# Two attentions with keys on partitions in one structure: turned scores one round later, causal mask added in place by VectorE

### Which function is being tuned?

```python
# layer 0, cross attention (name a_att in the kernel)
attn = jnp.einsum('bhqd,bhkd->bhqk', q, k) * scale
attn = jnp.clip(attn, -CLAMP, CLAMP)                      # CLAMP = 10000
attn = jax.nn.softmax(attn, axis=-1)
attn = jnp.where(jnp.any(jnp.isnan(attn)), 1.0 / Nkv, attn)
x = jnp.einsum('bhqk,bhkd->bqhd', attn, v).reshape(B, Nq, Cq)
return x @ Wo + bo
...
# layer 1, self attention (name dt in the kernel)
scores = jnp.einsum("bhqd,bhkd->bhqk", q, k) / jnp.sqrt(jnp.float32(HD))
scores = jnp.where(causal, scores, -jnp.inf)
attn = jax.nn.softmax(scores, axis=-1)
o = jnp.einsum('bhqk,bhkd->bhqd', attn, v).transpose(0, 2, 1, 3).reshape(b, s, L)
x = x + o @ w_up
```

### What was edited?

Both attentions become calls of one function. Turned scores of two groups are mixed with scores of the other two in both, but of batches one round older than before in the first attention. Heads and the final product follow up to two rounds later. In the second attention the causal mask goes onto the turned scores by a VectorE addition in PSUM (a transposed mask is loaded for it), no longer by matmul; the scores for the maximum keep their matmul. High parts and the spreading of the maximum move from VectorE to ScalarE there, and two reductions over 512 columns become one over 1024. The tile `outs` has one buffer, not two.

```diff
@@ GpSimd, both attentions: new body of a round @@
+def body(b, v):
+    u = v % 2
+    if has(b):
+        if clamp:
+            pool.wait_ge(s_place[v], (b - v) * 16 + 64)
+        else:
+            low_parts(b, v)
+            pool.wait_ge(s_low, b + 1)
+        wait(pool, s_second, b - 1)
+        for part in range(2):
+            i = pool.tensor_tensor(kd[u][part]..., ks[v][part]..., headsel..., ALU.mult)
+        i.then_inc(s_kd, 1)
+        wait(pool, s_first, b + 1)
+        for part in range(2):
+            i = pool.tensor_tensor(qd[u][part]..., qs[v][part]..., headsel..., ALU.mult)
+        i.then_inc(s_qd, 1)
+    if has(b - 2):
+        wait(pool, s_pv, b - 3)
+        pool.tensor_copy(vh[u][:, :, 0:8], V...).then_inc(s_vprep, 1)
@@ TensorE: scores; turned scores of the second attention lose their mask matmuls @@
+        if not clamp and has(t):
+            for g in groups:
+                pe.matmul(bank[g % 2][:], ident16[:], causal16[:]..., start=True, stop=False)
         for qp, kp in ((0, 0), (0, 1), (1, 0)):
...
-                        for g in range(NG):
-                            pe.matmul(turned_b[g][:], causal16[:, 0, :],
-                                      ident16[:].unsqueeze(1).broadcast_to([P, HG, P]), start=True, stop=False)
@@ TensorE: new body of a round (left out at the end: 16 products with the values) @@
+if has(t):
+    pe.wait_ge(s_kd, t + 1)
+    wait(pe, s_max, 2 * t)
+if has(t - 2):
+    wait(pe, s_expB, t - 2)
+if has(t) or has(t - 2):
+    score_phase(t, v, (0, 1), t - 2, (v - 2) % 4, (2, 3)).then_inc(s_first, 1)
+if has(t - 2):
+    pe.wait_ge(s_inA, t - 1)
+    pe.wait_ge(s_mrow, t - 1)
+    shift(u, (0, 1)).then_inc(s_shA, 1)
+if has(t - 4):
+    pe.wait_ge(s_outs, t - 3)
+    for g in range(NG):
+        i = pe.transpose(out_b[:, g * P:(g + 1) * P], outs[:, g * P:(g + 1) * P], ident[:])
+    i.then_inc(s_back, 1)
+if has(t - 1):
+    pe.wait_ge(s_mz, mz_steps * t)
+    wait(pe, s_out, t - 5)
+    pe.transpose(side_b[:, 0:P], mz[1 - u][:], ident[:]).then_inc(s_mt, 1)
+if has(t):
+    pe.wait_ge(s_max, 2 * t + 1)
+if has(t - 1):
+    pe.wait_ge(s_qd, t)
+    wait(pe, s_expA, t - 1)
+if has(t) or has(t - 1):
+    score_phase(t, v, (2, 3), t - 1, (v - 1) % 4, (0, 1)).then_inc(s_second, 1)
+if has(t - 4):
+    pe.wait_ge(s_heads, t - 3)
+    pe.transpose(out_b[:, 0:P], heads[u][:], ident[:]).then_inc(s_ht, 1)
+if has(t - 5):
+    pe.wait_ge(s_headT, t - 4)
...
+    pe.matmul(side_b[:, P:P + D], headT[1 - u][:], wo[:], start=True, stop=True).then_inc(s_y, 1)
+if has(t - 2):
+    pe.wait_ge(s_inB, t - 1)
+    shift(u, (2, 3)).then_inc(s_shB, 1)
+if has(t - 3):
+    pe.wait_ge(s_vprep, t - 2)
+    pe.wait_ge(s_expB, t - 2)
+    wait(pe, s_headT, t - 3)
...
@@ VectorE: new body of a round (left out: recip and heads of t - 4 in the middle, at the end mz of t and the residual of t - 5) @@
+if has(t):
+    dve.wait_ge(s_first, t + 1)
+    row_max(t, u, 0).then_inc(s_max, 1)
+if has(t - 2):
+    dve.wait_ge(s_first, t + 1)
+    in_place(1).then_inc(s_inB, 1)
...
+if has(t):
+    dve.wait_ge(s_second, t + 1)
+    row_max(t, u, 1).then_inc(s_max, 1)
+if has(t - 1):
+    dve.wait_ge(s_second, t + 1)
+    in_place(0).then_inc(s_inA, 1)
...
+def in_place(half):
+    both = banks[0:nk, 2 + 2 * half:4 + 2 * half, :]
+    if clamp:
+        return dve.tensor_scalar(both, both, limit[0:nk, 0:1], limit[0:nk, 1:2], ALU.min, ALU.max)
+    both = both.rearrange("p b (h q) -> p (b h) q", h=HG)
+    return dve.tensor_tensor(both, both, causalT[:].unsqueeze(1).broadcast_to([P, 2 * HG, P]), ALU.add)
@@ ScalarE: new body of a round (left out: four copies scaled by maxsel into mrow) @@
+if has(t - 2):
+    act.wait_ge(s_shA, t - 1)
+    wait(act, s_pv, t - 3)
+    exps(u, 0).then_inc(s_expA, 1)
+if has(t - 1):
+    act.wait_ge(s_mt, t)
+    wait(act, s_shB, t - 2)
...
+if has(t - 4):
+    act.wait_ge(s_ht, t - 3)
+    wait(act, s_y, t - 5)
+    act.activation(headT[u][:], out_b[:, 0:P], ACT.Copy).then_inc(s_headT, 1)
+if has(t - 2):
+    act.wait_ge(s_shB, t - 1)
+    exps(u, 1).then_inc(s_expB, 1)
+if not clamp and has(t + 2):
+    high_parts(t + 2, (v + 2) % 4)
+if has(t - 3):
+    act.wait_ge(s_pv, t - 2)
+    wait(act, s_back, t - 3)
+    act.activation(outs[:], out_b[:], ACT.Copy).then_inc(s_outs, 1)
@@ the calls @@
-        attend_clipped("a_att", own, Q, K, V, sums, small["a_wo"])
+        attend_both_ways("a_att", own, Q, K, V, NKV, small["a_wo"], X, sums)
...
-        attend_turned("dt", own, QT, KT, V, small["d_up8"], Z)
+        attend_both_ways("dt", own, QT, KT, V, P, small["d_up8"], Z)
```

More of the change, by code:

```diff
@@ L141, in build @@
         causal = sb("causal", [P, P])
+        causalT = sb("causalT", [P, P])
         causal16 = sb("causal16", [P, HG, P], BF16)
@@ L386, in attend_clipped @@
             probT = [f32(f"probT{i}", [nk, NG, HG * P]) for i in range(2)]
-            outs = [f32(f"outs{i}", [P, NG * P]) for i in range(2)]
-            recip = [f32(f"recip{i}", [P, H]) for i in range(2)]
+            outs = f32("outs", [P, NG * P])
+            recip = f32("recip", [P, H])
             heads = [f32(f"heads{i}", [P, P]) for i in range(2)]
             headT = [f32(f"headT{i}", [P, P]) for i in range(2)]
-            odd = f32("odd", [P, 2 * NQ])
-            anyodd = f32("anyodd", [P, 1])
-            limit = f32("limit", [P, 2])
+            if clamp:
+                odd = f32("odd", [P, 2 * NQ])
+                anyodd = f32("anyodd", [P, 1])
+                limit = f32("limit", [P, 2])
             out_b, side_b = bank[6], bank[7]
@@ L397, in attend_clipped @@
             s_place = [sem(f"{tag}_batch_placed{i}") for i in range(4)]
+            s_cast = sem(tag + "_qk_high")
+            s_low = sem(tag + "_qk_low")
             s_kd = sem(tag + "_keys_spread")
@@ L404, in attend_clipped @@
             s_limit = sem(tag + "_limit_ready")
-            s_first = sem(tag + "_first_scores")
-            s_second = sem(tag + "_second_scores")
+            s_first = sem(tag + "_first_phase")
+            s_second = sem(tag + "_second_phase")
             s_max = sem(tag + "_rowmax")
-            s_mz = sem(tag + "_rowmax_clipped")
+            s_mz = sem(tag + "_rowmax_ready")
             s_mt = sem(tag + "_rowmax_turned")
             s_mrow = sem(tag + "_rowmax_spread")
-            s_clip = sem(tag + "_clipped")
-            s_shifted = sem(tag + "_shifted")
-            s_exp = sem(tag + "_exp")
+            s_inA = sem(tag + "_in_place_a")
+            s_inB = sem(tag + "_in_place_b")
+            s_shA = sem(tag + "_shifted_a")
+            s_shB = sem(tag + "_shifted_b")
+            s_expA = sem(tag + "_exp_a")
+            s_expB = sem(tag + "_exp_b")
             s_pv = sem(tag + "_pv")
@@ L422, in attend_clipped, with over_rounds @@
             s_out = sem(tag + "_out_done")
+            mz_steps = 1 if clamp else 2
             def has(b):
                 return not isinstance(b, int) or 0 <= b < NB
[L427 to L430, removed]
+            def over_rounds(eng, body, last=NB + 5):
+                for t in range(8):
+                    body(t, t % 4)
+                with stepped(eng, 8, NB - 4, 4) as t:
                     for k in range(4):
                         body(t + k, k)
-                for t in range(NB - 4, NB + 3):
+                for t in range(NB - 4, last):
                     body(t, t % 4)
@@ L439, in attend_clipped, with _, place @@
             with nc.Block() as block:
[L440 to L451, removed]
+                if clamp:
+                    @block.sync
+                    def _(sp):
+                        def place(b, v):
+                            wait(sp, s_first, b - 1)
+                            for to, part in ((qs, Q), (ks, K)):
+                                for k in range(2):
+                                    sp.dma_start(to[v][k][:], part[k][:, bass.ds(b * P, P)]).then_inc(s_place[v], 16)
+                        for b in range(4):
+                            place(b, b)
+                        with stepped(sp, 4, NB, 4) as b:
+                            for k in range(4):
+                                place(b + k, k)
                 @block.gpsimd
@@ L463, in _ @@
                     i.then_inc(s_clear, 1)
[L465 to L486, removed]
+                    def low_parts(b, v):
+                        pool.wait_ge(s_cast, b + 1)
+                        keep_low(pool, ks[v][1][:], K[:, bass.ds(b * P, P)], ks[v][0][:])
+                        keep_low(pool, qs[v][1][:], Q[:, bass.ds(b * P, P)], qs[v][0][:]).then_inc(s_low, 1)
@@ L488, in _ @@
+                    over_rounds(pool, body, NB + 2)
                 @block.tensor
                 def _(pe):
-                    pe.wait_ge(s_odd, 2)
-                    pe.matmul(side_b[:, 0:1], ones[:], anyodd[:], start=True, stop=True).then_inc(s_oddsum, 1)
+                    if clamp:
+                        pe.wait_ge(s_odd, 2)
```

(87 more changed lines are left out.)

290 lines of the change are left out of this document (28 added, 262 removed).

### Where does the old version spend its time?

How to read it: one execution, slowest core, us unless ns; L and a number is a source line. 1 busy time by engine, 2 the same in 40 slices (tenths; PEclk the granted TensorE clock), 3 DMA queues, 4 the chain that set the end, 5 groups by cost and what they waited for, 6 DMA issues and landing times. The chain is left out here.

```text
span 2287.7 us, 41367 instructions
## 1 busy us (share of the span) xinstructions
PE 1916.9 (84%) x12403; PEld 1515.3 (66%) x12434; DVE 1548.5 (68%) x3185; ACT 1029.2 (45%) x2602; POOL 1149.6 (50%) x1146
## 2 busy tenths in 40 slices
PE   4677777347999999996699999997579996389998
PEld 3445444236888888884599999997345553378886
DVE  5666666776777777777666666666556665567776
ACT  2333334123555555553466565663223442245554
POOL 4544342225666666764233333333567674176664
PEclk9666666558999999998799999999789998589999
DMA  5100000005555555541000000000000000032222
GB/s 116 43 25 28 23 28 10 5 14 138 142 144 136 136 142 142 143 129 37 4 4 3 3 3 3 3 3 1 0 1 1 0 0 1 6 94 79 79 65 69
DMA packets 99837, 114.58 MB, mean 50 GB/s; under 512 B 18432, under 2 KB 55360, under 8 KB 99744
## 3 DMA queue, kind: packets, MB, share of 16 engines
q1 hardware_dynamic: 93744, 110.89, 18.3%
q10 hardware_dynamic: 6000, 2.57, 0.5%
HBM read 101.76 MB, written 3.28 MB: 46 GB/s over the span
## 5 line engine op out<-in xcount | busy, mean ns | idle before, releaser
L76 POOL TENSOR_TENSOR b_moe_hid_low<-b_moe_hid,b_moe_hid_high 128x512 fp32r<-128x512 f32 x256 | 331.7, 1296 | 168.8 <-ACT b_moe_hid_high L1206 167.2
L1212 ACT ACTIVATE bank<-bank 128x512 f32<-128x512 f32 x384 | 223.5, 582 | 369.9 <-PE bank L83 369.8
L1746 POOL TENSOR_TENSOR c_prob<-c_prob,c_recip 128x480 f32<-128x480 f32 x128 | 126.4, 988 | 306.2 <-DVE c_recip L1897 306.2
L1855 ACT ACTIVATE c_prob<-bank,c_shift 128x120 f32<-128x120 f32 x512 | 178.0, 360 | 180.3 <-DVE c_shift L1889 180.3
L1237 DVE TENSOR_TENSOR b_moe_gu<-bank,XC 128x512 f32<-128x512 f32 x256 | 176.8, 691 | 109.4 <-PE bank L83 108.3
L76 POOL TENSOR_TENSOR e_moe_hid_low<-e_moe_hid,e_moe_hid_high 128x512 fp32r<-128x512 f32 x128 | 165.8, 1296 | 83.8 <-ACT e_moe_hid_high L1206 83.0
L71 DVE CAST c_ts_high<-bank 128x480 fp32r<-128x480 f32 x128 | 84.9, 664 | 163.5 <-PE bank L1777 163.5
L1242 DVE TENSOR_TENSOR b_moe_hid<-bank,b_moe_gu 128x512 f32<-128x512 f32 x256 | 177.0, 691 | 8.7
L1206 ACT ACTIVATE b_moe_hid_high<-b_moe_hid 128x512 fp32r<-128x512 f32 x256 | 159.7, 624 | 5.8 <-DVE b_moe_hid L1242 5.1
L613 DVE TENSOR_REDUCE a_att_negmax<-bank 128x8 f32<-128x960 f32 x64 | 74.1, 1158 | 103.8 <-PE bank L506 99.6
L1777 PE MATMUL bank<-c_cs,mT 96*128 96x120 f32 x1024 | 136.5, 277 | 7.1 <-POOL c_wvp_low L76 4.9
(11 more groups left out here) (368 smaller groups left out, 5606.6 us busy)
## 6 DMA issues: line engine op xcount, KB each, us to landing
XC<-b_comb SPq DMA_DIRECT2D x256, 256.0 KB, 4.3
XC<-e_comb SPq DMA_DIRECT2D x64, 256.0 KB, 3.1
X<-in_x SPq DMA_DIRECT2D x4, 512.0 KB, 8.8
a_att_qs_high<-XC SPq DMA_DIRECT2D x32, 64.0 KB, 1.8
a_att_qs_low<-a_Q_low SPq DMA_DIRECT2D x32, 64.0 KB, 1.9
a_att_ks_high<-a_K_high SPq DMA_DIRECT2D x32, 64.0 KB, 1.9
a_att_ks_low<-a_K_low SPq DMA_DIRECT2D x32, 64.0 KB, 1.9
b_moe_w_gate<-in_b_wgT SPq DMA_DIRECT2D x8, 256.0 KB, 2.8
```

The source lines that it names most:

```text
L76: return eng.tensor_tensor(low.bitcast(F32R), x, high, ALU.subtract)
L1212: act.activation(gate_b[j % 4][:], gate_b[j % 4][:], ACT.Silu).then_inc(s_silu, 1)
L1746: pool.tensor_tensor(prob[k][:], prob[k][:], recip[:, k, :].unsqueeze(2).broadcast_to([P, HG, NKV]), ALU.mult).then_inc(s_norm, 1)
L1855: i = act.activation(prob[k][:, h, :], score_b[g % 2][:, h * NKV:(h + 1) * NKV], ACT.Exp, bias=shift[:, k, h:h + 1], accum_out=sums[:, k, ...
```

### How fast was the old version?

| what | value |
|---|---|
| time, median of 3 (lowest, highest) | 2288.22 us (2273.74, 2291.34) |
| profiled execution: its own time, its span | 2289.47 us, 2287.7 us |
| busy over the span: PE, DVE, ACT, POOL | 84%, 68%, 45%, 50% |
| first attention: 64 Exps, start of first and last | 84.6, 401.2 us |
| second attention: 128 Exps, start of first and last | 1692.8, 1921.1 us |
| granted clock, mean of the profiled execution | 0.882 |

### What happened to the run time?

The edit saved 4.8% of the run time.

The new kernel takes 2176.66 us (median of four, 2174.41 to 2178.36) against 2288.77 us, a ratio of 0.9523 with a 95% interval of [0.948, 0.9565]: 112 us less, below the forecast range of 2205 to 2275 us. The first attention gave nearly all of it, the second nearly nothing.

The account below looks back on a forecast made before the run. It took the order of the round to bound the first attention and GpSimd's loop with the first phase the second: 2288 - 66 + 5 + 14 = 2241 us, range 2205 to 2275.

Parts of the forecast that it names:

- What they leave is 7.5 us of TensorE: First attention: with the waits gone, a round still holds 7.5 us of TensorE work, plus the VectorE order and some handshakes.
- The forecast of 8.0 us a round: First attention: a round falls from about 10.05 to 8.0 us, -66 us in 32 rounds.
- where 5 were forecast: First attention: two more rounds of draining cost +5 us.
- VectorE's 6.1 us a round: First attention: VectorE is busy 6.1 us a round, two clips of 1.34 us among it.
- The new order computes both a phase or more before their use, so these waits should go: First attention: TensorE's waits for normalised heads and clipped maximum, 2.55 us a round together, should vanish.
- GpSimd now closes a loop: Second attention: GpSimd spreads queries only after the first phase, which waits for its keys; 7.3 to 7.8 us.
- 7.3 to 7.8 us: Second attention, GpSimd's loop: 5.2 us of GpSimd, the phase with two causal products (1.7 us), plus handshakes.
- about 5 us a round: Second attention: TensorE falls to this from 7.1 us, losing turned scores' causal products and running scores beside turned ones.
- VectorE's 6.7 us: Second attention: VectorE gains two additions over 1024 columns and loses about 1 us to ScalarE, some 6.7 us.
- The price of the mask, 1.34 us: Second attention: each VectorE addition over 1024 columns is priced as the clip, 1.34 us.
- +14 us: Second attention: the round goes from 7.36 to 7.8 us, making the kernel 14 us slower there.
- The strongest way to slower: Second attention at clock 0.66, 9.6 us a round (+72 us), first gaining only 42 us: near 2318; slower by over 1%: 0.08.

### Why was the prediction wrong?

The direction and the place were right, the size was not: 2241 us forecast, 2176.7 measured. The main cause of the gain is TensorE's clock in the first attention. The old order left TensorE two gaps in each round, in which it waited for VectorE, and there the granted clock was 0.66, a mixture of the two levels of 1.2 and 2.4 GHz (0.50 from 203.5 to 207 us of the old trace, 0.92 from 207 to 210.5 us, 0.50 again from 214 to 217.5 us); the new order halves the gaps, the clock is 0.95 to 0.98, and the same matmuls take 5.0 us of a round in place of 7.5.

The steps, one by one:

- The step that failed is the term for TensorE in the first attention: "What they leave is 7.5 us of TensorE", from which a round of 8.0 us was taken. The 7.5 us were read at clock 0.66 and kept for a round without the gaps; in the new kernel the same matmuls take 5.0 us. Eight useless matmuls put into each of the old gaps took the clock to 0.98 to 1.00 and the kernel from 2290.1 to 2214.1 us, with order and waits as they were. In us a round: 10.05 in the old order, 7.67 with the gaps filled, 7.36 with VectorE's short clip of the maximum kept apart from GpSimd's spreads as well, 6.27 in the new order. So, taken in this sequence, 2.38 of 3.78 us are the clock's, 0.31 come from the clip that VectorE and GpSimd no longer do at the same time, and 1.09 are left to the order. The split depends on the sequence: with that clip kept apart alone, at the low clock, the round fell by 0.60 us. The fall of TensorE's busy time, 2.5 us a round, gives the clock the same share. The forecast of 8.0 us a round missed by 1.7 us, some 55 us of the 64 us that were wrong; the second attention adds 15 us, and filling and draining the first attention, 9 us more than before where 5 were forecast, takes 4 us back.
- VectorE's 6.1 us a round in the first attention came out as 5.44 us, and it is now the fullest engine. Of the 0.68 us less, 0.46 us are the clip of the maximum, which fell from 0.745 to 0.284 us and which the forecast had taken as VectorE's work.
- "The new order computes both a phase or more before their use, so these waits should go" held for the maximum (no wait left) and in half for the heads (0.62 us a round left). A wait for ScalarE's Exp, 0.68 us a round, took part of the place.
- That a wait costs more than its own length was shown from the other side too: one wait more in the new order, for a ScalarE copy of 0.60 us that follows the Exp, brought the clock down to 0.84, the round from 6.27 to 7.37 us and the kernel to 2214.4 us. The Trainium skill, in "TensorE: Matmul & The Clock Gate", section "A second HAM failure mode: psum-queue depth-cycling", tells of another kernel in which short idle times between groups of matmuls, coming often, made the clock swing between its two levels. The trace agrees: 0.66 with gaps of about 1.3 us each, two a round.
- "GpSimd now closes a loop" in the second attention was right, "7.3 to 7.8 us" was not: the round is 6.99 us. The parts were priced well (GpSimd waits 1.80 us for the first phase, forecast 1.7 us for the phase, and is busy 5.0 us, 75.78 of 105 us, forecast 5.2), the handshakes too dear: 7.8 us allowed 0.9 us for them, and 0.15 us are left. With four buffers of spread queries in place of two, so that GpSimd need not wait for the phase, the kernel was 10 us faster. TensorE's "about 5 us a round" was 5.9, VectorE's 6.7 us was 5.6.
- The price of the mask, 1.34 us for each addition on VectorE, measured 1.22 us. The additions, 2.45 us a round, are no loss, since VectorE does not set the round: with the mask by matmul again, at the better of two places, the kernel takes 2191.7 us, 15 us more.
- "+14 us" for the second attention came out as nothing: from its first clearing to its last sum it took 256.6 us before and 255.9 after. Its rounds gained 8.1 us and its longer drain lost 7.6 us. With the new structure in the first attention alone the kernel takes 2179.8 us, which differs from the whole change by no more than the noise.
- The strongest way to slower, the second attention falling to clock 0.66, did not come: the granted clock is 0.99 to 1.00 in its rounds, though TensorE is now busy 0.84 of the time there and was busy 0.97. Only its start and drain stand at 0.50.

What stays open: how the 1.09 us a round that are left to the order are shared between the later use of the maximum and that of the heads, and how much of them is only the useless matmuls of the comparison, which with the waits left beside them took 0.3 us a round more than the old gaps. The two moves weren't tried apart. The first attention's clock still stands at 0.95 to 0.98, and its drain at 0.50.

### What carries over to other kernels?

Busy time of TensorE at a low granted clock is not work: convert it to full clock before summing, and ask whether the change closes the gaps that held the clock down. If so, look for the engine that is next in line (here VectorE, busy 0.87 of the round); if a change opens a gap, count its length and what the clock then costs (a wait put into each round of the new kernel's first attention cost 1.10 us, over half of it through the clock). Where a wait of TensorE cannot be removed, matmuls of no use in it are a cheap test, and here were worth 76 us by themselves; and two moves that help one by one can hurt together: with four buffers of spread queries the kernel took 2166.4 us, 2148.6 with TensorE's second shift moved up behind the second phase, 2158.8 with VectorE's heads moved ahead of its clip or addition, and 2186.5 with both, as the early shift then waited for the late clip.

### What did the runs show of the hardware?

- A 16-column VectorE operation from SBUF to SBUF (a tensor-scalar clip) took between 0.293 and 1.183 us where GpSimd ran its spreads of 512 columns at that time, and 0.293 to 0.296 us when a wait kept the two apart; the kernel before gained 17 us by that wait alone. The Trainium skill, "SBUF — State Buffer", section "Who interferes with whom", says that such operations of VectorE may take a pair of ports that they share with GpSimd, and that whoever comes first holds it for a whole instruction. The trace agrees: of 32 clips in the old trace, all 26 that took over 0.31 us ended 0.02 to 0.04 us after the end of a spread. Its place behind the reduction that it reads is not the cause: put back there in the new kernel, it took 0.294 us. Where four buffers let GpSimd spread earlier, single clips of the new kernel took up to 1.05 us again.
- Where matmuls over all 128 rows stand among products of 32 rows changes their cost: two pairs a round in the second attention, 1.2 us of TensorE by themselves, lengthened the round by 1.32 us in the middle of a phase (45 us of the kernel) and by 0.50 us at its head (15 us). In the middle they parted two products that otherwise ran side by side.
- The granted clock answers to short gaps that come each round: 0.66 with two gaps of about 1.3 us in a round of 10.05 us, 0.98 to 1.00 with useless matmuls in them, 0.84 where one wait was added to a round of 6.27 us.
